# Routing the last token pair ahead of its shared work, building the overflow lists within the first eight experts, and holding scatters to three in flight

**Trace summary.** How to read it: one execution, slowest core, us unless ns; L and a number is a source line. 1 busy time by engine, 2 the same in 40 slices (tenths; PEclk the granted TensorE clock), 3 DMA queues, 4 the chain that set the end, 5 groups by cost and what they waited for, 6 DMA issues and landing times.

```text
span 869.4 us, 12221 instructions
## 1 busy us (share of the span) xinstructions
PE 635.4 (73%) x2938; PEld 478.9 (55%) x2938; DVE 556.2 (64%) x1772; ACT 252.7 (29%) x559; POOL 468.5 (54%) x503
## 2 busy tenths in 40 slices
PE   2278895000089886789999657999999999999940
PEld 1244552000078773466666535788888888888720
DVE  3778775999958776999999632434445354443522
ACT  1113434778023321122222221322323223232200
POOL 4457875563012221067766671366766667677662
PEclk9679999555589998899999787999999999999985
DMA  8235657785000204555443525699999999999587
GB/s 293 111 110 167 215 191 277 285 336 205 0 7 25 89 25 145 168 184 168 167 161 117 179 104 179 168 254 232 257 232 251 247 237 254 228 254 252 74 183 231
DMA packets 84834, 157.78 MB, mean 181 GB/s; under 512 B 10688, under 2 KB 55168, under 8 KB 84800
## 3 DMA queue, kind: packets, MB, share of 16 engines
q1 hardware_dynamic: 54144, 103.23, 35.8%
q0 software_dynamic: 29792, 53.25, 26.1%
q10 hardware_dynamic: 864, 0.93, 0.3%
HBM read 88.66 MB, written 68.70 MB: 181 GB/s over the span
## 4 chain that ended last, share of the span: by engine, by line
PE 54%; DVE 24%; issue 9%; DMA 5%; POOL 2%; DVEq 2%; ACT 1%; another core or an unknown queue 1%; SPq 1%; POOLq 0%
PE psum L963 12%; PE psum L756 7%; PE psum L976 6%; PE psum L967 6%; PE psum L981 4%; PE psum L951 4%; PE psum L796 3%; PE psum L894 3%; DVE qT L1351 2%; DVE hh L1398 2%; DMA acc<-hh,toki 2%; PE psum L738 2%; PE psum L728 1%; DVE Z L1512 1%; DVE Z L1511 1%
## 5 line engine op out<-in xcount | busy, mean ns | idle before, releaser
L689 POOL DMA_INDIRECT acc<-hh,toki x128 | 199.1, 1555 | 97.5 <-DVE hh L1733 59.0
L1733 DVE TENSOR_SCALAR hh<-psum,wtok 128x256 f32<-128x256 f32 x128 | 56.0, 479 | 157.7 <-DMA acc<-hh,toki 84.4
L652 POOL DMA_INDIRECT xs_rows<-Z,slot x96 | 101.0, 1052 | 47.1 <-issue 26.3
L963 PE MATMUL psum<-qT,Z 128*128 128x256 f32 x512 | 121.4, 380 | 1.2 <-DVE hh L1723 0.8
L963 PEld LDWEIGHTS psum<-qT,Z 128*128 128x128 f32 x512 | 92.4, 190 | 11.7 <-issue 1.9
L578 POOL TENSOR_TENSOR rstd<-mv,neghalf 128x1 f32<-128x1 f32 (+1 forms) x48 | 30.7, 639 | 121.9 <-DVE mv L1222 121.9
L756 PE MATMUL psum<-wt,hTs 128*128 128x512 f32 x128 | 61.7, 627 | 12.8 <-ACT hTs L1057 7.7
L779 PE MATMUL psum<-bad,onesf 128*128 128x1 f32 x2 | 0.6, 348 | 94.8 <-DVE bad L1421 94.8
L1156 ACT ACTIVATE qT<-psum 128x512 f32<-128x512 f32 x64 | 38.1, 597 | 105.0 <-PE psum L951 103.1
L967 PE MATMUL psum<-qT,Z 128*112 128x256 f32 x256 | 65.8, 379 | 0.0
L976 PE MATMUL psum<-Z,hh 128*128 128x256 f32 x256 | 60.6, 380 | 1.2 <-DVE hh L1723 1.2
(11 more groups left out here) (293 smaller groups left out, 1340.3 us busy)
## 6 DMA issues: line engine op xcount, KB each, us to landing
Z<-in_wexp SPq DMA_DIRECT2D x66, 496.0 KB
xs_rows<-fill POOLq DMA_DIRECT2D x64, 272.0 KB, 2.8
Z<-xs_rows SPq DMA_DIRECT2D x64, 272.0 KB
Z<-kv_rows SPq DMA_DIRECT2D x16, 688.0 KB
kv_rows<-Z SPq DMA_DIRECT2D x12, 688.0 KB, 3.9
acc<-fill POOLq DMA_DIRECT2D x4, 1024.0 KB, 8.7
ctxH_s<-in_ctxH SPq DMA_DIRECT2D x16, 224.0 KB, 3.9
wt<-in_wd SPq DMA_DIRECT2D x66, 48.0 KB
```

The source lines that it names most:

```text
L652: pool.indirect_dma_start(out=xs_rows[:, :], out_offset=bass.IndirectOffsetOnAxis(ap=slot[:, t, k:k + 1], axis=0), in_=H[:, t, :], in_offs ...
L689: pool.indirect_dma_start(out=acc[s % 2][:, :], out_offset=bass.IndirectOffsetOnAxis(ap=toki[:, g, j:j + 1], axis=0), in_=y_sb[:, s, j, :] ...
L963: m = pe.matmul(pA[par][:, g * CAP:(g + 1) * CAP], wgu_sb[:, s, k, g * P:(g + 1) * P], xT[:, par, k, :], start=(k == 0), stop=(k == 1))
L1733: m = dve.tensor_scalar(y_sb[:, s, j, :], pY[par][:, j * D:(j + 1) * D], wtok[:, g, j:j + 1], None, ALU.mult)
```

**Timings so far.**

| quantity | value |
|---|---|
| time, median of 3 | 869.97 us (868.85 to 871.05) |
| profiled execution | 871.03 us, span 869.4 us |
| mean granted TensorE clock | 0.881 |
| busy: TensorE matmuls, VectorE, GpSimd, ScalarE | 635.4, 556.2, 468.5, 252.7 us |
| chain that ended last | TensorE 54%, VectorE 24%, issue 9%, DMA 5% |
| GpSimd scatters `xs_rows<-Z,slot`, 96 | 101.0 us busy, 1052 ns each |
| GpSimd additions `acc<-hh,toki`, 128 | 199.1 us busy, 1555 ns each |

**Reference program.**

```python
x = x + tanh(g_xattn[0]) * cross_attention(layernorm(x), ctx, ctx)
x = x + tanh(g_ffn[0])   * sparse_ternary_ffn(layernorm(x))
x = x + tanh(g_xattn[1]) * long_convolution(ctx, ctx, layernorm(x))   # 16 heads
x = x + tanh(g_ffn[1])   * moe(layernorm(x))

def moe(x):                                   # T=2048, 64 experts, top 6, F=176
    scores = softmax(x @ gate_w.T)
    topk_w, topk_ids = top_k(scores, 6)
    topk_w = topk_w / (topk_w.sum(-1) + 1e-20)
    comb = zeros(T, 64); comb[t, topk_ids] += topk_w
    g, u = split(einsum('th,efh->tef', x, w_gate_up))
    routed = einsum('tef,ehf->th', silu(g) * u * comb[:, :, None], w_down)
    sg, su = split(x @ ws_gate_up.T)          # shared experts, 352 wide
    shared = (silu(sg) * su) @ ws_down.T
    return routed + shared
```

**Patch.** The last pair's addition, normalisation, routing and ranks are put ahead of the shared work that is still open (that of the sixth to the eighth pair), and use other PSUM banks than the turns before. The overflow lists are no longer built ahead of the first expert: their matmuls stand between those of experts 0, 2, 5 and 6, and VectorE's steps between its steps for the first eight experts. The padding moves to GpSimd alone, behind its additions for the first eight experts. The first transposes of the experts no longer wait for the shared work; the first expert's matmuls wait for the seventh pair's, the first down projection for the eighth's. Each scatter counts on one of three semaphores and, from the fourth on, first waits for the scatter three before it.

```diff
-        x3p, r_turn, r_log, r_rank = banks[4], banks[5], banks[6][:, 0:2 * E], banks[6][:, 2 * E:4 * E]
-        s_up, s_y = [banks[7], banks[5], banks[7]], banks[4]
+        LASTP = NPAIR - 1
+        r_turn, r_log, r_rank = banks[5], banks[6][:, 0:2 * E], banks[6][:, 2 * E:4 * E]
+        x3ps = [banks[0] if u == LASTP else banks[4] for u in range(NPAIR)]
+        s_ups = [[banks[1], banks[2], banks[3]] if u == LASTP else [banks[7], banks[5], banks[7]] for u in range(NPAIR)]
+        s_ys = [banks[6] if u == LASTP else banks[4] for u in range(NPAIR)]
+        ov_p = [pC[par][:, CAP:2 * CAP] for par in range(2)]
 
...
@@ -649,26 +655,50 @@
                 pool.tensor_tensor(rstd[:, 2 * n:2 * n + 2], mv[:, 2 * n:2 * n + 2, 1], neghalf[:, 0:2], ALU.pow).then_inc(rstd5_ready, 1)
 
             def scatter(t, k):
+                m = t * K + k
+                if m >= FLIGHT:
+                    pool.wait_ge(scattered[m % FLIGHT], 16 * (m // FLIGHT))
                 pool.indirect_dma_start(
                     out=xs_rows[:, :],
                     out_offset=bass.IndirectOffsetOnAxis(ap=slot[:, t, k:k + 1], axis=0),
-                    in_=H[:, t, :], in_offset=None).then_inc(scattered, 16)
+                    in_=H[:, t, :], in_offset=None).then_inc(scattered[m % FLIGHT], 16)
 
             pow_pair(0)
             for u in range(NPAIR):
                 pool.wait_ge(slots_ready, u + 1)
                 for k in range(K - 1):
+                    if u + 1 == LASTP and k == 2:
+                        pow_pair(LASTP)
                     scatter(2 * u, k)
-                if u + 1 < NPAIR:
+                if u + 1 < LASTP:
                     pow_pair(u + 1)
                 scatter(2 * u, K - 1)
                 for k in range(K):
                     scatter(2 * u + 1, k)
 
+            for a in range(FLIGHT):
+                pool.wait_ge(scattered[a], 16 * NT * K // FLIGHT)
+
+            def add_rows(i, g, first):
+                e, s, turn = 8 * i + g, g % 4, 4 * i + g // 2
+                pool.wait_ge(y_ready, e + 1)
+                alone(pool, "pool")
+
+                if not (first and g < 2):
+                    pool.wait_ge(added[s % 2], 32 * turn)
+                    alone(pool, "pool")
+                for j in range(2):
+                    pool.indirect_dma_start(
+                        out=acc[s % 2][:, :], out_offset=bass.IndirectOffsetOnAxis(ap=toki[:, g, j:j + 1], axis=0),
+                        in_=y_sb[:, s, j, :], in_offset=None, compute_op=ALU.add).then_inc(added[s % 2], 16)
+
+            for g in range(8):
+                add_rows(0, g, True)
+
             pool.wait_ge(ov_ready, 1)
-            pool.wait_ge(scattered, 16 * NT * K)
             n = pool.value_load(nov_i[0:1, 0:1], min_val=1, max_val=MAXB // 2)
             with pool.Fori(0, n) as b:
+                pool.tensor_copy(gcol[:, :], gidx[:, bass.ds(2 * b, 2)]).then_inc(gcol_ready, 1)
                 pool.wait_ge(gcol_ready, b + 1)
...
 
-            def add_rows(i, g, first):
-                e, s, turn = 8 * i + g, g % 4, 4 * i + g // 2
...
-                if n >= 2:
+                if n == LASTP:
+                    pe.wait_ge(prod_done, NH)
+                elif n >= 2:
                     pe.wait_ge(base_ready, n - 1)
                 elif n:
...
@@ -874,13 +892,17 @@
 
             def shared_up(w, c):
                 f0, fw = FS[c]
-                if c == 2:
+                if w == LASTP:
+                    pe.wait_ge(prod_done, NH)
+                elif c == 2:
                     pe.wait_ge(shid_ready, 3 * w + 1)
-                elif c == 0 and w:
+                elif c == 1:
+                    pe.wait_ge(rT_ready, w + (2 if w == LASTP - 1 else 1))
+                elif w:
                     pe.wait_ge(shid_ready, 3 * w)
                 for g in range(2):
                     for k in range(2):
...
+                    pe.wait_ge(slots_ready, NPAIR)
+                else:
+                    pe.wait_ge(x3_done, min(2 * w + 4, NT))
+                if w == LASTP - 1:
+                    pe.wait_ge(base_ready, w)
                 for j in range(2):
                     for c, (f0, fw) in enumerate(FS):
-                        m = pe.matmul(s_y[:, j * D:(j + 1) * D], shid[0:fw, par, c, j * P:(j + 1) * P],
+                        m = pe.matmul(s_ys[w][:, j * D:(j + 1) * D], shid[0:fw, par, c, j * P:(j + 1) * P],
...
+                if v_ < NPAIR - 1:
+                    if w >= 0:
+                        shared_down(w)
+                    if u >= 0:
+                        shared_up(u, 0)
+                        shared_up(u, 1)
+
+            x3_turn(LASTP)
+            shared_down(LASTP - 2)
+            shared_up(LASTP - 1, 0)
+            r_turns(LASTP)
+            logits(LASTP)
+            shared_up(LASTP - 1, 1)
+            ranks(LASTP)
+            shared_up(LASTP - 1, 2)
+            for c in range(3):
+                shared_up(LASTP, c)
+            shared_down(LASTP - 1)
+            shared_down(LASTP)
+
...
+            def ov_counts():
+                pe.matmul(ov_p[0][0:E, 0:P], macc[:, 0, :], ones[:, :], start=True, stop=True)
+                pe.matmul(ov_p[0][:, P:P + E], ones[:, :], macc[:, 0, :], start=True, stop=True)
+
+            def ov_prefix():
+                pe.wait_ge(ov_vals, 1)
+                pe.matmul(ov_p[0][:, 0:E], nb_b[:, :], trii[:, :], start=True, stop=True)
+                pe.matmul(ov_p[0][:, E:2 * E], nb_b[:, :], tri[0:E, 0:E], start=True, stop=True)
+
+            def ov_rows(first, last, par):
+                pe.wait_ge(ov_vals, 2)
+                for v in range(first, last):
+                    pe.matmul(ov_p[par][:, (v - first) * P:(v - first + 1) * P], bvals[:, v, :], ident[:, :], start=True, stop=True)
...
                 m.then_inc(guA_done, 1)
+                if between:
+                    between()
...
+            extra = {5: lambda: ov_rows(0, 2, 1), 6: lambda: ov_rows(2, 3, 0)}
...
-            pe.wait_ge(base_ready, NPAIR)
             transposes(0, 0, True)
             transposes(0, 1, True)
-            up(0, 0, True)
+            pe.wait_ge(base_ready, NPAIR - 1)
+            up(0, 0, True, ov_counts)
             transposes(0, 2, False)
             up(0, 1, True)
             transposes(0, 3, False)
-            up(0, 2, False)
+            up(0, 2, False, ov_prefix)
+            pe.wait_ge(base_ready, NPAIR)
             down_pair(0, 0)
             for g in range(4, WS, 2):
-                pair(0, g, False)
+                pair(0, g, extra)
             with pe.Fori(1, E // WS) as i:
                 for g in range(0, WS, 2):
-                    pair(i, g, False)
+                    pair(i, g)
...
+            x3_add(LASTP)
+            x3_stats(LASTP)
+            x3_moments(LASTP)
+            normalise(LASTP)
+            shared_out(LASTP - 2)
+            shared_hidden(LASTP - 1, 0)
+            choose(LASTP)
+            shared_hidden(LASTP - 1, 1)
+            weight_rows(LASTP)
+            place(LASTP)
+            shared_hidden(LASTP - 1, 2)
+            for c in range(3):
+                shared_hidden(LASTP, c)
+            shared_out(LASTP - 1)
+            shared_out(LASTP)
...
-            with dve.Fori(0, n) as b:
-                dve.tensor_copy(gcol[:, :], gidx[:, bass.ds(2 * b, 2)]).then_inc(gcol_ready, 1)
-                dve.wait_ge(padded, 32 * b + 32)
-                alone(dve, "dve")
...
                 dve.wait_ge(silC_done, e + 1)
+                if copies:
+                    copies()
                 dve.tensor_tensor(hid1[ODD * par:ODD * par + F1, par], sil1[:, par], pC[par][64:64 + F1, 0:CAP], ALU.mult).then_inc(xhid_ready, 1)
...
+            copies = {0: ov_counts, 2: ov_prefix, 5: lambda: ov_rows(0, 2, 1), 6: lambda: ov_rows(2, 3, 0)}
+            then = {1: ov_blocks, 3: ov_owner, 4: ov_values, 7: ov_lists}
             for g in range(8):
                 weights(0, g)
                 if g >= 1:
-                    expert_hidden(g - 1, (g - 1) % 2, g < 3)
+                    expert_hidden(g - 1, (g - 1) % 2, g < 3, copies.get(g - 1))
                 if g >= 2:
                     weigh(0, g - 2, True)
+                if g in then:
+                    then[g]()
+            dve.wait_ge(ov_ready, 1)
+            n = dve.value_load(nov_i[0:1, 0:1], min_val=1, max_val=MAXB // 2)
             with dve.Fori(1, E // 8) as i:
                 for g in range(8):
                     weights(i, g)
```

More of the change, by code:

```diff
@@ L60, in build @@
     LAG = 4
+    FLIGHT = 3
     xs_rows = nc.dram_tensor("xs_rows", (E * T + P, ROW), f32, kind="Internal").ap()
@@ L201, in build @@
         ov_w = sb("ov_w", [P, 3, E])
-        ov_c = sb("ov_c", [P, 2, E])
+        ov_c = sb("ov_c", [P, E])
+        ov_f = sb("ov_f", [P, 2, E])
         bvals = sb("bvals", [P, 3, P])
@@ L303, in build @@
         slots_ready = sem("slots_ready")
-        scattered = sem("scattered")
```

(123 more changed lines are left out.)

22 lines of the change are left out of this document (4 added, 18 removed).

**Forecast.** Bound by two chains meeting at the first expert: GpSimd's scatters, and TensorE's and VectorE's waits for shared work, lists and padding. Gains of 9.5, about 4 and about 2.5 us make 16, less givebacks 13: 857 us, 850 to 866.

**Effect.** Slower: a run takes 0.83% more time than it did.

The changed kernel takes 879.16 us (median of ten, 873.82 to 881.54) against 871.0 us for the kernel before in the same runs: ratio 1.0083, 95% interval 1.0059 to 1.0107. It is slower by some 7 us. All ratios here compare fast runs only, and three of these ten runs, at 881.0 to 881.5 us, count as slow.

A forecast was written before the change was run, and what follows sets the result against it.

The forecast's parts named there:

- gain of 16 us ahead of the experts: Before the first expert: earlier transposes 9.5 us, VectorE freed of the padding about 4, earlier last-pair routing about 2.5.
- 3 us given back: Taken off the 16 us gain: list matmuls between experts, about 2 us, and part of the DMA slack.
- some DMA slack: DMA engines, 0.18 busy before the experts, would now carry additions and weights; 1 us given back.
- Transposes without the wait for the shared work: At the first expert, TensorE's transposes can start near 528 us instead of 537.8: 9.5 us gained.
- Scatters ended earlier by the last pair's earlier route: Ahead of the experts, earlier routing saves GpSimd's 3.03 us wait for the last pair: about 2.5 us gained.
- VectorE free of the padding: At the first expert, about 4 of the 7.6 us from transposes to VectorE's first product go.
- List steps between experts: The overflow lists' matmuls, now between experts, give back about 2 us.
- The way to the other side: Scatters landing in 6 us, three in flight: last 24 take 18 us longer, about 874 us; slower given 0.06.

**Why the prediction was wrong.**

The forecast was 857 us, within 850 to 866, from a gain of 16 us ahead of the experts and 3 us given back. The kernel became slower instead: 879 us against 871.

**Main cause.** The change moves the padding of the overflow blocks from a quiet place, ahead of the first expert, into the loop of the experts, on GpSimd, which there adds every expert's result. GpSimd waits for each of the two padding scatters until it has landed. In the kernel before they were issued 3.2 us apart and nothing else needed GpSimd; in the loop the padding holds GpSimd for 14.3 us. The landing itself went from 2.4 us, with the DMA engines 0.18 busy and 65 GB/s moved, to between 4.6 and 5.7 us, beside expert weights, rows and additions, with the engines 0.94 and then 0.65 busy and 241 and 226 GB/s. The landing follows the load: with the padding put behind the last expert's addition, the DMA engines 0.24 busy, the same scatters landed in 2.5 us each. The trace lists, for the padding scatter's line before and after:

```profile
DMA to landing us min/median/max: 2.4/2.4/2.4
```

```profile
DMA to landing us min/median/max: 4.6/5.1/5.7
```

The Trainium skill, DMA: Bandwidth & Descriptors, section "Anatomy of one DMA — SWDGE (gpsimd) path", puts most of the fixed part of such a DMA down to the receipt of the write, and in "Latency and other measured facts" says that this part is smaller when HBM is less loaded. The landings of 2.4 and 4.6 to 5.7 us agree in direction; how the extra 2.2 to 3.3 us split between the receipt and the queue at the DMA engines, no run here shows.

Behind GpSimd, VectorE waited 7.8 us for a buffer, and TensorE stood twice, 1.57 and 3.81 us, and then worked for a part of the time at the lower of its two levels (1.2 GHz; granted clock 0.72 and 0.76 in the ten microseconds of the second stand and the ten behind it). From the seventh to the ninth pair of experts it took 28.5 us instead of 18.0: 10.5 us lost, 5.4 of them in the two stands and 5.1 behind them at the lower clock. The loss varies: in two other executions with the awaited padding in the loop, one of them without the limit on the scatters, TensorE stood once, 3.5 us, and lost 5.6 and 5.8 us; the kernel before with the padding moved lost 8.7 us. It is lost for good, since TensorE works without a pause from there to the last pair of experts but for 1.2 us that the kernel before stands too: 205.00 us in both kernels.

Three further kernels show it. The kernel before with only the padding moved takes 879.9 us, a ratio of 1.0075 (1.0021 to 1.0128), as slow as the full change with 1.0083. The changed kernel with the same two scatters issued between additions, each looked for only two experts later, takes 868.3 us, ratio 0.9955 (0.9908 to 1.0001), and loses nothing from the seventh to the ninth pair of experts. With the padding behind all experts TensorE keeps its whole lead through the loop, though the rest of the kernel grows from 41.6 to 57.8 us and the time is 890.3 us.

**The step that failed.** The prediction took the padding off VectorE's path and booked that as a gain; it did not price it where it went. It counted only the list matmuls (2 us) and some DMA slack (1 us) as given back, and had no term for GpSimd standing in the loop, where the runs show 14.3 us of GpSimd and 10.5 us of TensorE. The trace of the kernel before held the warning: each padding scatter had an awaited landing, and in the loop GpSimd's additions took 1.86 us each and four of them 7.4 us out of the 9.0 us of a pair of experts. That leaves 1.6 us of slack a pair, so the stand of 14.3 us that was then measured needs some nine pairs to be worked off (an estimate from these numbers), while the buffers between VectorE and GpSimd hold four experts.

**The terms ahead of the experts.** All sizes here come from one execution of each kernel. Transposes without the wait for the shared work: forecast 9.5 us, measured 9.9 (2.7 us from the request of the rows instead of 12.6). Scatters ended earlier by the last pair's earlier route: forecast 2.5 us, measured 0.5. With three in flight the last 24 scatters started within 32.4 us, against 32.9 before; without that limit within 29.9, so the earlier route is worth some 3 us and the limit takes most of it back. Even so the unlimited kernel's experts did not start earlier, as the last shared work then ended last: 53.28 us from the seventh pair's first scatter to the first pair of experts, against 52.75 with the limit. VectorE free of the padding: forecast 4 us, measured a loss of about 2 between the first transposes and the last matmuls of the first pair of experts (15.2 us instead of 13.0). VectorE had indeed been held until 544.3 us, but TensorE had gone on with the next experts' transposes and projections and stood only 0.81 us for it:

```profile
546.33 1.97 PE L963 MATMUL psum<-qT,Z 128*128 128x256 f32 x8 [0.81 <-DVE hh L1723]
```

The kernel before with this wait taken away had its first experts only 1.0 us earlier. In the changed kernel TensorE had stood 7.34 us ahead of the transposes, against 1.01 before, and the granted clock was 0.70 between 530 and 540 us: the first transposes took 2.27 us instead of 1.06 and the eight matmuls behind them 3.62 instead of 1.97. These 2.9 us are more than the 0.81 us won. In sum 8.3 us instead of 16. Less the list steps below, 5.2 us are what the rest of the change is worth, so even with the padding out of the way the kernel would have missed the forecast of 13; with the two scatters issued between the additions it took 4 to 5 us less than the kernel before, by an interval that just reaches no change.

**List steps between experts.** Forecast 2 us, measured 3.1 to 3.2 us, between the first and the fourth pair of experts, in every form of the changed kernel. The larger part is TensorE waiting 1.70 us for VectorE's product behind the list's last steps:

```profile
573.23 1.99 PE L1016 MATMUL psum<-Z,hh 128*128 128x256 f32 x8 [1.70 <-DVE hh L1773]
```

**The way to the other side.** The prediction named late scatters under three in flight, the last 24 of them 18 us longer, with 874 us. The direction came, the reason did not: the last 24 scatters started within 32.4 us against 32.9 before, and without the limit the kernel took 877.1 us, ratio 1.0053 (1.002 to 1.0086), still slower than the kernel before.

**What to carry to other kernels.**

When work leaves a path, price it at its new place: which engine issues it, what that engine does there for others, and how long its awaited DMAs take under that load. A wait for a landing was cheap on an engine that nobody needed and dear in a loop where the same engine empties the buffers behind a full TensorE; issue the DMA there and look for it some turns later. An engine that was idle until late is only worth moving if the bottleneck stood for it: read the bottleneck's own idle time, not that of the engine that was held.

**What was not expected of the hardware.**

- A loop on GpSimd from 1 to a bound of 1 ran once. (The bound is 1, as the loop from 0 to it padded one block pair.) It issued two padding scatters more, which cost TensorE 4.1 us.
- While the last scatters are issued, other engines have stalls without a named releaser: ScalarE 9.10 us up to 511.9 us and 8.80 us up to 521.1 us and 4.58 us up to 526.0 us with unlimited scatters, VectorE 11.91 us up to 529.0 us in the changed kernel, and 9.47 us up to 526.7 us in the chain of the kernel before. In all three the last one ends 4.0 to 4.5 us behind the start of the last scatter (521.49, 524.68 and 522.73 us). Their cause stays open; no run here was aimed at them.
